# Retention attention in a decoder kernel: y's two parts turned by plain transposes and added on VectorE, head mean taken out of the value weights on chip

## The chip, the cores and the metric

One Trainium2 chip, all 8 cores. A batch row of 512 tokens is worked on by two cores, each of which gives one half of the tokens; the cores exchange nothing. The metric is the device time in microseconds of the slowest core.

## The reference

```python
def group_norm(y, g, b):
    yh = y.reshape(y.shape[0], y.shape[1], HEADS, HEAD)
    mu = jnp.mean(yh, axis=-1, keepdims=True)
    var = jnp.var(yh, axis=-1, keepdims=True)
    yh = (yh - mu) * jax.lax.rsqrt(var + EPS)
    return yh.reshape(y.shape) * g + b
def msr(x, Wq, Wk, Wv, Wg, Wo, gg, gb, D):
    q, k, v = (x @ Wq), (x @ Wk), (x @ Wv)      # each reshaped to (b, s, HEADS, HEAD)
    scores = jnp.einsum('bnhd,bmhd->bhnm', q, k) * D
    y = jnp.einsum('bhnm,bmhd->bnhd', scores, v).reshape(b, s, H)
    y = group_norm(y, gg, gb)
    return jax.nn.silu(x @ Wg) * y @ Wo
for i in range(2):
    ret = msr(layer_norm(x), Wq[i], Wk[i], Wv[i], Wg[i], Wo[i], gg, gb, D) + x
    x = gelu(layer_norm(ret) @ W1[i] + b1[i]) @ W2[i] + b2[i] + ret
```

H is 512, with 8 heads of 64; FF is 2048; the sequence is 512. After these two layers follow a quantised expert layer and a gated MLP with a router, which the change leaves alone but for the names of some semaphores. D is a causal decay mask.

The mean of y over a head's 64 columns is linear in v, so y - mean(y) is what one gets from value weights whose columns, per head, have their mean taken out.

## The kernel before

Everything is float32 in and out. Each large product is made of three products of rounded halves (`split_product`, L201 to L203): high by high, high by low, low by high. So each weight chunk has to be split on chip into a rounded high part and a low remainder before TensorE can use it.

A layer has four chunks of attention weights and four of FFN weights. An attention chunk `g` is 2048 columns per partition: q, k, v, g of 512 each. Two chunks are in SBUF at a time (`rawA`, `WA`, index `g % 2`). Columns 0 to 1023 are split by GpSimd (high L1608, low L1637), columns 1024 to 2047, v and g, by ScalarE (high, L841) and VectorE (low, `w_in` at L1075; the helper `low` records all such subtractions at L1075).

A layer's attention is eight items (`ITEMS`): a chunk (two heads) by a half of the sequence, in the order chunk 0 and 1 first half, 0 and 1 second half, 2 and 3 first half, 2 and 3 second half. Item `n` is software-pipelined over two or more steps, written out by hand in `attn_item` of each engine; each engine works strictly in the order of its list, with semaphores between engines. What matters here, in item i, for the y of item i - 1:

- TensorE: keys and values in rows (`kv_rows`), q (`role`), `values(n - 1)` that gives y turned, with a high and a low part of v side by side, in PSUM bank 4; `key_turn(n)`; half of the output product of n - 2; `sum_turn(n - 1)`; the other half; `scores(n)`; `key_state` where the half is the first; g; `turn_back(n - 1)`.
- ScalarE: `k_rows` (L888), in items 0, 3, 4 and 7 the `split_in` of a chunk (L841), q's high part (L894), v's high part (L896), `y_copy(n - 1)` (L879) of bank 4 to `yT`, k's high part (L875), then `y_square(n - 1)` (L883), the high parts of the masked scores (L918), silu of g (L924), `y_affine` (L864), `gated_hi` (L871).
- VectorE: v decayed (L1234), q's low part, `split_in` in items 3 and 4 (L1075; in item 0 after k), k's low part, one output row block added (L1206, odd items), `y_sum(n - 1)` (L1180, L1182), a second output row block, masking (L1213), `sum_state` (L1223, first halves), `y_scale(n - 1)` (L1188), masking, low parts, `gate` (L1194), `gated_low`.
- GpSimd: in items 3, 4 and 7 (and 0 in layer 1) the first half of a chunk's split (L1608, L1637), low parts of v (L1650) and k, the power -1/2 of the variance (`y_pow`, L1612), a low part of the scores (L1643).

`sum_turn` (L436) is where y comes back to rows: for two token tiles and two heads, `yT` (its 128 partitions are the 64 high and the 64 low rows of y) is the stationary operand and a constant of 128x64 is the moving one: two stacked identities minus 1/64. One float32 matmul thus turns y, adds its two parts and takes out the mean. The trace has two passes for each of the four. `turn_back` (L443) turns the normalised y again by two transposes.

The last y of a layer runs through the first FFN item. In item 7 `sum_turn` comes after the scores, together with the transposes of the layer norm (L329). At the start `first_split_in` splits chunk 0 on ScalarE (L834, L835) and VectorE, ahead of the first turned x. SyncE's queue issues all loads in one fixed order; the chunk after next is loaded once its place in `rawA` has been split.

## Time and profile before

| what | value |
|---|---|
| device time, median of 3 runs (lowest to highest) | 527.64 us (525.38 to 528.77) |
| the profiled execution: its own time | 528.93 us |
| its span on the slowest core (core 1) | 527.1 us |
| spans of the other cores | 522.0 to 524.6 us |
| busy: TensorE, VectorE, GpSimd, ScalarE | 95%, 69%, 46%, 39% |
| chain that ended last: TensorE, VectorE, GpSimd, issue | 70%, 10%, 7%, 7% |
| attention of layer 0 and 1, about | 16 to 113 us, 204 to 300 us |

All rows further down are of core 1, the slowest. Times in them count from the start of its span. Busy time of matmuls is modelled, since they are pipelined: a group of eight passes is best read from first start to last end.

### The profile page before, as it was taken

The numbers are of one execution on the slowest core, as the hardware profiler recorded it, in microseconds if no ns is written. First come the engines' busy times: TensorE is split into PE (matmuls) and PEld (weight loads), VectorE is DVE, ScalarE is ACT, GpSimd is POOL, SyncE is SP. The second block draws the span as 40 slices with busy tenths as digits, with TensorE's granted clock in tenths as the row PEclk, the third lists the DMA queues.
The fourth block names the chain that finished last, engine by engine and source line by source line (L and its number), as shares of the span: only waits on it lengthen the run. The fifth ranks groups of instructions, "written<-read, shape, count | busy, mean of one in ns | idle before, by whom it ended". The sixth has DMA issues, their size and how long they took to land.

```text
span 527.1 us, 8820 instructions; the slowest of 8 cores (522.0 to 527.1 us)
## 1 busy us (share of the span) xinstructions
PE 500.5 (95%) x3520; PEld 442.7 (84%) x3520; DVE 363.5 (69%) x578; ACT 207.8 (39%) x395; POOL 240.6 (46%) x178
## 2 busy tenths in 40 slices
PE   6799999999999999999999899999999889999997
PEld 2598999888999988989999899999986446999996
DVE  5847666769656265767666786587587984698883
ACT  2344545473433123454545644144431631343220
POOL 1512763583463264226725742642554601565750
PEclk9889999999999999999999999999999999899999
DMA  8502302424222020022006283212023000243611
GB/s 221 207 1 101 101 1 64 176 82 160 81 81 99 21 80 1 1 77 103 24 0 240 87 304 131 80 58 103 1 81 119 1 1 1 75 161 126 240 41 40
DMA packets 10344, 47.07 MB, mean 89 GB/s; under 512 B 1728, under 2 KB 2112, under 8 KB 5952
## 3 DMA queue, kind: packets, MB, share of 16 engines
q1 hardware_dynamic: 10016, 46.42, 24.7%
q8 instruction: 28, 0.46, 0.4%
q10 hardware_dynamic: 288, 0.09, 0.1%
q14 instruction: 12, 0.10, 0.1%
HBM read 45.99 MB, written 0.52 MB: 88 GB/s over the span
## 4 chain that ended last, share of the span: by engine, by line
PE 70%; DVE 10%; POOL 7%; issue 7%; ACT 3%; DMA 2%; SPq 0%; POOLq 0%; ACTq 0%; DVEq 0%
PE bank L201 21%; PE bank L203 20%; PE bank L202 20%; PE bank L393 2%; PE bank L436 2%; DMA raw_in<-wa_attn_dram 2%; POOL ffn_hidden L1608 1%; POOL w_in L1637 1%; PE bank L420 1%; POOL w_in L1628 1%; POOL y_rstd L1612 1%; PE bank L380 1%; PE bank L443 1%; POOL rstd L1617 1%; POOL w_in L1608 1%
## 5 line engine op out<-in xcount | busy, mean ns | idle before, releaser
L201 PE MATMUL bank<-x_turned,w_in 128*128 128x256 f32 x528 | 152.6, 289 | 0.4 <-issue 0.4
L203 PE MATMUL bank<-x_turned,w_in 128*128 128x256 f32 x528 | 150.6, 285 | 0.0
L202 PE MATMUL bank<-x_turned,w_in 128*128 128x256 f32 x528 | 150.5, 285 | 0.0
L201 PEld LDWEIGHTS bank<-x_turned,w_in 128*128 128x128 f32 x528 | 102.2, 194 | 2.7 <-ACT x_turned L1049 0.9
L202 PEld LDWEIGHTS bank<-x_turned,w_in 128*128 128x128 f32 x528 | 102.4, 194 | 0.9
L1608 POOL TENSOR_TENSOR ffn_hidden<-hidden,one 128x512 fp32r<-128x512 f32 x41 | 49.8, 1217 | 115.1 <-ACT hidden L961 77.3
L203 PEld LDWEIGHTS bank<-x_turned,w_in 128*128 128x128 f32 x528 | 102.3, 194 | 0.0
L1075 DVE TENSOR_TENSOR ffn_hidden<-hidden,ffn_hidden 128x512 fp32r<-128x512 f32 x41 | 55.5, 1362 | 47.7 <-POOL ffn_hidden L1608 47.7
L201 PE MATMUL bank<-w_out,ffn_hidden 128*128 128x512 f32 x164 | 64.6, 394 | 0.0
L202 PE MATMUL bank<-w_out,ffn_hidden 128*128 128x512 f32 x164 | 64.1, 391 | 0.0
L203 PE MATMUL bank<-w_out,ffn_hidden 128*128 128x512 f32 x164 | 63.9, 390 | 0.0
L1637 POOL TENSOR_TENSOR w_in<-raw_in,w_in 128x1024 fp32r<-128x1024 f32 x24 | 62.5, 2603 | 1.9
L961 ACT ACTIVATE hidden<-bank,params 128x256 f32<-128x256 f32 x64 | 30.2, 474 | 71.3 <-PE bank L203 71.2
L1608 POOL TENSOR_TENSOR w_in<-raw_in,one 128x1024 fp32r<-128x1024 f32 x24 | 45.9, 1913 | 11.0 <-DMA raw_in<-wa_attn_dram 7.8
L1075 DVE TENSOR_TENSOR w_in<-raw_in,w_in 128x1024 fp32r<-128x1024 f32 x24 | 45.4, 1896 | 2.2 <-ACT w_in L841 1.7
L847 ACT ACTIVATE w_out<-raw_out 128x1024 fp32r<-128x1024 f32 (+2 forms) x25 | 30.0, 1201 | 32.3 <-PE bank L203 32.3
L201 PE MATMUL bank<-w_in,x_turned 128*128 128x256 f32 x128 | 37.7, 295 | 1.3 <-DVE x_turned L1075 1.1
L1075 DVE TENSOR_TENSOR w_out<-raw_out,w_out 128x1024 fp32r<-128x1024 f32 (+2 forms) x27 | 37.6, 1391 | 1.9 <-ACT w_out L847 1.8
L203 PEld LDWEIGHTS bank<-w_out,ffn_hidden 128*128 128x128 f32 x164 | 30.8, 188 | 6.6
L202 PE MATMUL bank<-w_in,x_turned 128*128 128x256 f32 x128 | 36.2, 282 | 0.0
L203 PE MATMUL bank<-w_in,x_turned 128*128 128x256 f32 x128 | 36.2, 282 | 0.0
L201 PEld LDWEIGHTS bank<-w_out,ffn_hidden 128*128 128x128 f32 x164 | 30.9, 188 | 6.0 <-issue 0.4
(231 smaller groups left out, 921.0 us busy)
## 6 DMA issues: line engine op xcount, KB each, us to landing
raw_in<-wa_mlp_dram SPq DMA_DIRECT2D x9, 1024.0 KB, 5.4
raw_in<-wa_attn_dram SPq DMA_DIRECT2D x8, 1024.0 KB, 5.1
raw_in<-wa_ffn_dram SPq DMA_DIRECT2D x8, 1024.0 KB, 7.5
raw_out<-wb_ffn_dram SPq DMA_DIRECT2D x8, 1024.0 KB, 5.3
raw_out<-wb_mlp_dram SPq DMA_DIRECT2D x9, 512.0 KB, 3.2
raw_out<-wb_attn_dram SPq DMA_DIRECT2D x8, 256.0 KB, 2.7
quant_area_attn<-quant_w_dram SPq DMA_DIRECT2D x1, 1024.0 KB, 7.5
quant_area_attn<-x_rows_dram SPq DMA_DIRECT2D x1, 1024.0 KB, 10.6
```

Of the source, the lines that this page charges most:

```text
L201: pe.matmul(out_, wh, vh, start=start, stop=False)
L202: pe.matmul(out_, wh, vl, start=False, stop=False)
L203: return pe.matmul(out_, wl, vh, start=False, stop=stop)
L380: mm = pe.matmul(bank[4][:, 0:4 * HEAD], kR[:, part, t, :], v, start=(t, part) == (0, 0), stop=(t, part) == (HT - 1, 1))
L393: mm = pe.matmul(bank[2 + r][:, j * HALF:HALF + j * P], kT[rows, n % 2, kp, keys], qT[rows, n % 2, qp, rest], start=(kp, qp) == (0, 0), st ...
L420: mm = pe.matmul(o[:, rest], vH[:, n % 2, t, r, :, :].rearrange("p s n -> p (s n)"), S_diag[:, r, 0, cols], start=t == 0 and h == 0, stop= ...
L436: mm = pe.matmul(bank[5][:, at_:at_ + HEAD], yT[:, r, t * P:(t + 1) * P], centre[:, :], start=True, stop=True)
L847: act.activation(WB[:, g % 2, 0, 0:n], rawB[:, g % 2, 0:n], ACT.Copy).then_inc(s["wb_hi"], 1)
L961: act.activation(hid[:, ft, :], bank[ft][:, 0:HALF], ACT.Gelu_apprx_tanh, bias=b1[:, l * CHUNKS + c, ft:ft + 1]).then_inc(s["f_gelu"], 1)
L1075: return dve.tensor_tensor(dst, full, f(hi), ALU.subtract)
L1608: return pool.tensor_tensor(hi, full, one[:, 0:1].to_broadcast([P, n]), ALU.mult)
L1637: pool.tensor_tensor(WA[:, g % 2, 1, 0:WSPLIT], rawA[:, g % 2, 0:WSPLIT], f(WA[:, g % 2, 0, 0:WSPLIT]), ALU.subtract).then_inc(s["wa_lo_fi ...
```

## The change

`sum_turn` does four plain transposes of `yT` against the identity, each of 128 columns, into the whole of bank 5. A new function `y_add` on VectorE adds the two halves of each by a reduction over the pair and writes y to `yn` in SBUF. `y_square` and `y_scale` read `yn` in place of bank 5. The mean is taken out of the value weights: `centre_values` on VectorE, for each of the eight attention chunks, sums the 64 columns of each of the 8 blocks of v in `rawA` (step 0) and adds -1/64 of the sum to them (step 1), before ScalarE's `split_in` of that chunk, which waits for it. The constant, its load and its set-up are dropped (`MASKS`, the number of loads waited for, goes from 6 to 5). The waits of `combine` use one semaphore instead of four.

```diff
@@ tensor: sum_turn @@
                 if n:
                     pe.wait_ge(s["gated_low"], n)
-                else:
-                    pe.wait_ge(s["centre_set"], 1)
                 for t in range(HT):
                     for r in range(2):
-                        at_ = (t * 2 + r) * HEAD
-                        mm = pe.matmul(bank[5][:, at_:at_ + HEAD], yT[:, r, t * P:(t + 1) * P], centre[:, :], start=True, stop=True)
+                        at_ = (t * 2 + r) * P
+                        mm = pe.transpose(bank[5][:, at_:at_ + P], yT[:, r, t * P:(t + 1) * P], ident[:, :])
                 mm.then_inc(s["a_summed"], 1)
@@ sync @@
-                             (ident2[:, :], consts[:, P:P + HEAD]), (mask[:, 0:HALF], consts[:, P + HEAD:P + HEAD + HALF]),
+                             (mask[:, 0:HALF], consts[:, P + HEAD:P + HEAD + HALF]),
@@ scalar: first_split_in, split_in, y_square @@
                 act.activation(WA[:, 0, 0, 0:WSPLIT], rawA[:, 0, 0:WSPLIT], ACT.Copy).then_inc(s["wa_hi_first"], 1)
+                act.wait_ge(s["v_centred"], 2)
                 act.activation(WA[:, 0, 0, WSPLIT:2048], rawA[:, 0, WSPLIT:2048], ACT.Copy).then_inc(s["wa_hi_rest"], 1)
...
                 act.wait_ge(s[f"raw_in{g % 2}"], 16 * (g // 2 + 1))
+                if g < WEIGHT_CHUNKS and g // CHUNKS % 2 == 0:
+                    act.wait_ge(s["v_centred"], 2 * attn_number(g) + 2)
...
-                act.wait_ge(s["a_summed"], n + 1)
-                act.activation(ysq[:, :, :].rearrange("p j n -> p (j n)"), bank[5][:, 0:HALF], ACT.Square).then_inc(s["y_squared"], 1)
+                act.wait_ge(s["y_added"], n + 1)
+                act.activation(ysq[:, :, :], y_both, ACT.Square).then_inc(s["y_squared"], 1)
@@ vector @@
+            def centre_values(g, step):
+                a = attn_number(g)
+                v = rawA[:, g % 2, WSPLIT:WSPLIT + KT * P].rearrange("p (j n) -> p j n", n=HEAD)
+                if step == 0:
+                    dve.wait_ge(s[f"raw_in{g % 2}"], 16 * (g // 2 + 1))
+                    if a:
+                        dve.wait_ge(s["v_centred"], 2 * a)
+                    dve.tensor_reduce(value_sums[:, :], v, AX.X, ALU.add).then_inc(s["v_centred"], 1)
+                else:
+                    dve.wait_ge(s["v_centred"], 2 * a + 1)
+                    dve.scalar_tensor_tensor(out=v, in0=value_sums[:, :].unsqueeze(2).to_broadcast([P, KT * 2, HEAD]), scalar=-1.0 / HEAD,
+                                             in1=v, op0=ALU.mult, op1=ALU.add).then_inc(s["v_centred"], 1)
+            def centre_both(g):
+                centre_values(g, 0)
+                centre_values(g, 1)
             def first_split_in():
+                centre_both(0)
                 dve.wait_ge(s["wa_hi_first"], 1)
...
+            def y_add(n):
+                dve.wait_ge(s["a_summed"], n + 1)
+                if n:
+                    dve.wait_ge(s["a_turned"], n)
+                dve.tensor_reduce(y_both, y_turned[:, :, :, :].rearrange("p j s n -> p j n s"), AX.X, ALU.add).then_inc(s["y_added"], 1)
...
                 dve.tensor_tensor(yn[:, :, :].rearrange("p t (r n) -> p (t r) n", r=2),
-                                  bank[5][:, 0:HALF].rearrange("p (j n) -> p j n", n=HEAD),
+                                  y_both,
                                   yrs[:, :].unsqueeze(2).to_broadcast([P, 4, HEAD]), ALU.mult).then_inc(s["y_normed"], 1)
@@ vector: attn_item @@
                 low(qT[:, n % 2, 1, :], bank[1][:, 0:HALF], qT[:, n % 2, 0, :]).then_inc(s["q_low"], 1)
+                if n == 0:
+                    centre_values(1, 0)
...
                 low(kT[:, n % 2, 1, :], bank[0][:, 0:HALF], kT[:, n % 2, 0, :]).then_inc(s["k_low"], 1)
+                if n == 0:
+                    centre_values(1, 1)
...
-                if n == 0:
-                    dve.tensor_scalar(centre[:, :], ident2[:, :], -1.0 / HEAD, None, ALU.add).then_inc(s["centre_set"], 1)
...
                 if i == NI - 1:
                     ln_rows(2 * l + 1, 0)
                     mask_scores(n, 0)
                     mask_scores(n, 1)
+                    y_add(n - 1)
                 if 1 <= i < NI - 1:
+                    y_add(n - 1)
                     y_sum(n - 1)
...
                 if i >= 2:
                     gated_low(n - 1)
+                if i in (2, 3):
+                    centre_both(chunk_of(2 * l, i))
@@ vector: ffn_item @@
+                if i in (5, 6) and not last:
+                    centre_both(chunk_of(2 * l + 2, i - 5))
                 if i < 2:
                     add_out(n - 1 + i, "a_out", "a_added")
                 if i == 0:
+                    y_add(n)
                     y_sum(n)
```

## Rows read from the trace of the kernel before

**Rows 1.** The page, part 1: busy us and share of the span, per engine.

```profile
PE 500.5 (95%) x3520; PEld 442.7 (84%) x3520; DVE 363.5 (69%) x578; ACT 207.8 (39%) x395; POOL 240.6 (46%) x178
```

**Rows 2.** Waits of TensorE, 32 to 115 us (us in total, times, longest).

```profile
PE bank L443 <- DVE y_rows L1188: 1.7, 2, 1.2
```

**Rows 3.** Timeline of TensorE: start us, busy us, line, operation, tiles, count.

```profile
59.33 1.01 PE L436 MATMUL bank<-centre_stacked,y_parts 128*128 128x64 f32 x8
63.39 0.38 PE L443 MATMUL bank<-ident,y_rows 128*128 128x128 f32 x2
...
106.25 1.05 PE L329 MATMUL bank<-ident,x_rows 128*128 128x128 f32 x8
```

**Rows 4.** Timeline of item 3 on VectorE, ScalarE and GpSimd.

```profile
58.02 2.01 DVE L1075 TENSOR_TENSOR w_in<-raw_in,w_in 128x1024 fp32r<-128x1024 f32 x1
...
59.95 0.41 DVE L1075 TENSOR_TENSOR attn_work<-bank,attn_work 128x256 fp32r<-128x256 f32 x1
...
60.88 0.41 DVE L1180 TENSOR_REDUCE y_square_sums<-y_squares 128x4 f32<-128x256 f32 x1
...
62.60 0.42 DVE L1188 TENSOR_TENSOR y_rows<-bank,y_rstd 128x256 f32<-128x256 f32 x1
...
60.38 0.39 ACT L883 ACTIVATE y_squares<-bank 128x256 f32<-128x256 f32 x1 [0.92 <-PE bank L436]
...
61.56 1.01 POOL L1612 TENSOR_TENSOR y_rstd<-y_var_eps,minus_half 128x4 f32<-128x4 f32 x1 [0.93 <-DVE y_var_eps L1182]
```

**Rows 5.** Timeline of items 2, 4 and 5: scaling of y, sum, back-turn.

```profile
51.67 0.42 DVE L1188 TENSOR_TENSOR y_rows<-bank,y_rstd 128x256 f32<-128x256 f32 x1
...
52.53 0.38 PE L443 MATMUL bank<-ident,y_rows 128*128 128x128 f32 x2
...
74.18 0.42 DVE L1188 TENSOR_TENSOR y_rows<-bank,y_rstd 128x256 f32<-128x256 f32 x1
...
74.72 0.38 PE L443 MATMUL bank<-ident,y_rows 128*128 128x128 f32 x2
...
82.55 0.42 DVE L1180 TENSOR_REDUCE y_square_sums<-y_squares 128x4 f32<-128x256 f32 x1 [0.29 <-ACT y_squares L883]
...
85.62 0.39 PE L443 MATMUL bank<-ident,y_rows 128*128 128x128 f32 x2
```

**Rows 6.** Ends of items 2 and 3, and VectorE's idle time before f_low.

```profile
54.87 0.42 DVE L1075 TENSOR_TENSOR y_gated_parts<-bank,y_gated_parts 128x256 fp32r<-128x256 f32 x1 [0.45 <-ACT y_gated_parts L871]
...
54.58 1.89 POOL L1608 TENSOR_TENSOR w_in<-raw_in,one 128x1024 fp32r<-128x1024 f32 x1
...
56.10 1.05 ACT L841 ACTIVATE w_in<-raw_in 128x1024 fp32r<-128x1024 f32 x1
58.59 0.60 ACT L879 ACTIVATE y_parts<-bank 128x512 f32<-128x512 f32 x1 [0.64 <-PE bank L420]
...
69.44 0.60 ACT L879 ACTIVATE y_parts<-bank 128x512 f32<-128x512 f32 x1 [0.33 <-PE bank L420]
...
L1075 DVE TENSOR_TENSOR ffn_hidden<-hidden,ffn_hidden 128x512 fp32r<-128x512 f32 x41 | 55.5, 1362 | 47.7 <-POOL ffn_hidden L1608 47.7
```

**Rows 7.** Groups of instructions by line (busy us, mean ns, idle before).

```profile
L1348 DVE TENSOR_REDUCE quant_scales<-quant_w_turned 128x1 f32<-128x512 f32 x4 | 2.6, 681 | 2.9 <-ACT quant_w_turned L979 2.9
...
L904 ACT ACTIVATE attn_work<-k_rows 128x256 fp32r<-128x256 f32 x8 | 3.3, 408 | 0.0
```

**Rows 8.** VectorE beside GpSimd (timeline), and a 2 us stretch (windows).

```profile
115.06 0.98 DVE L1182 SCALAR_TENSOR_TENSOR y_var_eps<-y_square_sums,decays 128x4 f32<-128x4 f32 x1
...
113.63 2.39 POOL L1637 TENSOR_TENSOR w_in<-raw_in,w_in 128x1024 fp32r<-128x1024 f32 x1
...
20.13 2.00 DVE L1575 CAST ident_bf<-ident 128x128 bf16<-128x128 f32 x1
...
19.70 2.36 POOL L1637 TENSOR_TENSOR w_in<-raw_in,w_in 128x1024 fp32r<-128x1024 f32 x1
...
24.00:26.00 2.00, 1.81 (x13) 1.73 (x14) 1.18 (x2) 0.83 (x1) 0.69 (x1) 0.50 0.03 8
```

## What I expected before the run

> **What bounds the kernel now.** I read the page's busy times first: TensorE is busy 500.5 us, 95% of the span [rows 1], so an edit that takes passes off TensorE can pay, and one that makes TensorE wait costs in full. Then the waits of TensorE in the attention part of layer 0: the longest is for the back-turn of y (L443), which waits for VectorE's y_rows twice, 1.7 us in all [rows 2]; it is item 1 and item 7 that wait, so there the chain of small steps already sets the time, and TensorE's own work does not. Then the timeline of single items. In items 2 to 6 TensorE does not wait at all: the back-turn, at 52.53, 63.39, 74.72 and 85.62 [rows 3, 5], comes every 10.9 to 11.3 us and starts the moment TensorE gets to it. The question is how much room the y chain has in these items. The reader is to see it in item 3: the last of the DVE rows, the scaling of y, ends at 62.60 + 0.42 = 63.02, and the back-turn starts at 63.39 [rows 3, 4]. The room is 0.37 us.
>
> **TensorE's saving.** L436 is eight passes for four matmuls, 1.01 us [rows 3]. A transpose is one pass: two take 0.38 and eight take 1.05 us [rows 3], so four take 0.38 + 2 x 0.112 = 0.60, and the change saves 1.01 - 0.60 = 0.41, or four passes at 0.112 = 0.45 us. I take 0.45, since neighbouring instructions close up by whole passes. 16 items make 7.2 us, if all of it reaches the end.
>
> **What the y chain gains in length.** Before: turn (PE), square (ACT), sum and eps (DVE), power (POOL 1.01 us), scale (DVE), back-turn (PE). Now an addition on DVE stands between turn and square. It reads 512 elements per partition; reductions of 128x512 take 681 ns [rows 7]. No row has such an order of operands out of PSUM, so I bound it by the 128x256 reduction below (0.41, y_square_sums) and by the 128x1024 pass over w_in above (2.01) [rows 4], and take 0.68, the row with the same number of elements. A handover costs some 0.05 to 0.1 us (60.38 + 0.39 = 60.77 to 60.88 [rows 4]).
> The square and the scaling read SBUF in place of PSUM. The row for an ACT copy from SBUF of that size says 408 ns, the square out of PSUM 390 [rows 4, 7]: 0.02 us, which I drop.
> The Trainium skill, "VectorE: DVE Perf Modes", section on the TRN2 errata, gives ScalarE 52 cycles more from SBUF than from PSUM, which is an estimate of 0.04 us per square; over the six items where the chain decides, that would add 0.3 us where the rows add 0.1.
>
> Item by item, times of layer 0:
> - Items 2 and 6. DVE has room before the sum. Turn 0.45 earlier, addition and handover 0.75 later: the scaling ends 0.3 later, 51.67 + 0.42 + 0.33 = 52.42, against a back-turn before at 52.53 [rows 5]. TensorE arrives at 52.08 and waits 0.4. Net -0.06 each: the saving is eaten.
> - Item 3. DVE is the late one: it does the w_in split (until 60.03), q and k, and an addition of the output, and is free only at 60.88, where the sum started [rows 4]. The earlier turn is worth nothing. Addition 60.88 to 61.56, square to 62.0, sum at 62.05: 1.17 later. The scaling ends 63.02 + 1.17 = 64.19, the back-turn starts at 64.24 in place of 63.39: +0.85.
> - Item 4. DVE has no output to add here, so its addition of y's parts follows k at once and moves the sum by 0.7 only. The scaling (74.18 to 74.60) stood behind the state's sum, which needs TensorE and comes earlier by what TensorE saves; the power ends by about 74.06, the scaling at 74.5. Back-turn 74.5 for 74.72 [rows 5]: -0.2.
> - Item 5. DVE was free 0.29 before 82.55 [rows 5], at 82.26. Addition, square, sum at 83.35: 0.8 later, of which gaps further down give back 0.2. Back-turn +0.6.
> - Items 1 and 7 and the last item, done in the first FFN item: the chain set the time already; item 1's square waits for ACT in any case. 7 and the FFN item get +0.25 together.
>
> Sum for a layer: -0.06 + 0.85 - 0.2 + 0.6 - 0.06 + 0.25 = 1.4; two layers 2.8 us slower, where 7.2 us of passes were taken away.
>
> **The centring.** Eight chunks, each a reduction over 512 columns (0.68 [rows 7]) and a scalar_tensor_tensor over 512. No row has that in SBUF; by its elements I give it the same 0.68, with 0.41 (256 elements) and 2.01 (1024, beside POOL) as bounds [rows 4]. That is 1.4 us a chunk, 11 us of DVE in all. By place:
> - Chunks 4 and 5 (of layer 1) stand in FFN items 5 and 6, where DVE idles 47.7 us before the f_low instructions over the FFN and MLP items [rows 6]: 0. That the two chunks have landed by then I take from the order of the loads (issued once the chunks of FFN items 3 and 4 are split). If that cover were gone it would be 1.4 us each.
> - Chunk 1 sits in item 0, around k's split: the reduction fits in DVE's wait for ACT, and the second half is done while TensorE runs scores. 0.
> - Chunks 2 and 3 (of each layer) stand at the end of DVE's items 2 and 3. There POOL is splitting weights. A DVE instruction with two SBUF operands does not run beside it: the small scalar_tensor_tensor at 115.06 took 0.98 us and ended with POOL's L1637, which began at 113.63 [rows 8]; w_in at 58.02 took 2.01. So in item 2: y_gated_parts is done at 54.87 + 0.42 = 55.29, reduction until 55.95, then a wait for POOL's L1608 (54.58 + 1.89 = 56.47 [rows 6]), centred at 57.15. Three things are behind it: v_decayed on DVE, for which TensorE's turn of the keys has room; ACT's split_in (56.10 before [rows 6]), which now waits for v_centred, 1.05 later, with q_hi, v_hi and y_copy behind it. y_copy had 0.64 us of room in item 3, 0.33 in item 4 [rows 6], q_hi waited for TensorE anyway, so y_copy slips by some 0.15; and POOL's L1637, pushed to 57.15, holds DVE's w_in split until 59.5, so that it ends 0.65 later. k's low part is then 0.6 later, DVE free at 61.5 in place of 60.88. Item 3 becomes +1.5 in place of +0.85.
> - Item 4 repeats it with the smaller room: the turn itself starts 0.35 to 0.4 late, k is 0.6 late. -0.2 becomes +0.5.
> That is 1.35 per layer, 2.7 in all. If no collision came, it would be near 0; if POOL's second instruction ran ahead of the waiting DVE one, 2.4 more in each of four items.
> - Chunk 0, at the start. DVE gets 1.4 us more, ACT's second copy waits for it: x_turned is about 0.95 later. On the slowest core DVE stands afterwards behind POOL anyway: the ident_bf copy took 2.00 us, from 20.13 to the end of POOL's L1637 (19.70 + 2.36) [rows 8]. It must only be issued before 22.06, which it is. 0 here, with bounds of -2.7 (this core's matmuls ran at 0.50 of the clock, that is at 1.2 GHz, at 24 to 26 us after idle time before 24 [rows 8]; without that, the twelve passes of scores, twelve of g and four of state take half) and +3 (another core falls behind).
> - The dropped load (ident_stacked), the centre constant (one DVE instruction in item 0) and the renamed semaphores of combine(): 0; none is waited for.
>
> **Sum.** 2.8 + 2.7 + 0 = 5.5 us. The profiled execution took 528.93 us with a span of 527.1; it would take 534.4. The median shown is 1.3 below the profiled one, so 527.64 + 5.5 = 533.1 us.
>
> **Rivals.**
> 1. The centring is covered (the scalar_tensor_tensor does not wait, y_copy's room takes the rest): 527.64 + 2.8 = 530.4. For it: 0.64 us of room in item 3. Against it: 0.33 in item 4, and the 0.98 us row. Chance 0.23.
> 2. Other side: the chain stays ahead of the back-turn. If addition plus handover added less than 0.37 + 0.45 us also in items 3 and 5, items 2 to 6 would keep 0.45 each: 10 x 0.45 = 4.5, 523.1; with the waits of items 1 and 7 gone too, 520.4. It decides at how late DVE reaches the addition in item 3. Against it: DVE had no idle before 60.88. Chance 0.12, of which 0.06 for more than 1%.
> 3. POOL overtakes the waiting DVE instruction, or the start slips on the slowest core: 3 to 9.6 us on top, 536 to 543. Chance 0.18.
> 4. My forecast, 531.5 to 535.5: 0.47.
>
> **Numbers.** One per cent, about what a measurement tells from no change, is 5.3 us: above 532.9 is slower, below 522.4 faster. Slower: 0.6 of case 4 and case 3, 0.46. Faster: 0.06, and 0.02 for what I have not seen. The rest, 0.46, within 1%. The range takes in cases 1 and 4 and the near part of 3, and the bound where the start gains: 528 to 538.
>
> **What would show it.** In the profile after: four passes at the turn, near 0.6 us; the addition near 0.68; TensorE waiting for y_rows at L443's transposes in items 2 to 6, longest in item 3 (1.4) and some 6 us over the ten items, where before only items 1 and 7 waited; the scalar_tensor_tensor at the end of item 2 stretched to over a microsecond, and the ACT split_in of items 3 and 4 waiting for it; items 3, 4 and 5 longer than before, 2 and 6 not. I am wrong if the back-turn does not wait, if the addition takes 0.4, or if ten item periods shorten by 0.45.

## The result, and the profile after

The changed kernel takes 533.82 us, median of 4 runs (533.52 to 534.10), against 527.87 us for the kernel before (4 runs, 525.38 to 528.77). The ratio is 1.0120, with a 95% interval of 1.0094 to 1.0146: about 6 us or 1.2% slower, with the whole interval above 1. Some executions on all 8 cores are slower whatever the kernel, with the cores of one die at a lower granted clock; every median below leaves them out. The profiled execution took 533.72 us with a span of 531.8 on core 5. Line numbers moved: the turn is now L438, the back-turn L445, the addition L1205, the squares L888, their sum L1211, the scaling L1219, the centring L1148 and L1151, a VectorE low part L1080.

The page's busy line, of the kernel after:

```profile
PE 496.9 (93%) x3456; PEld 435.1 (82%) x3456; DVE 383.8 (72%) x609; ACT 209.0 (39%) x395; POOL 244.8 (46%) x178
```

TensorE has less to do than before [rows 1], and the kernel is longer: its share fell to 93%. The groups by line (count, busy time, mean ns, idle before them), of the kernel after, core 5:

```profile
L1205 DVE TENSOR_REDUCE y_rows<-bank 128x256 f32<-128x512 f32 x16 | 11.0, 685 | 2.3 <-PE bank L438 2.2
L438 PE MATMUL bank<-ident,y_parts 128*128 128x128 f32 x64 | 10.1, 279 | 1.1 <-DVE y_gated_parts L1080 0.8 <-ACT y_parts L884 0.3
L1219 DVE TENSOR_TENSOR y_rows<-y_rows,y_rstd 128x256 f32<-128x256 f32 x16 | 8.5, 529 | 6.0 <-POOL y_rstd L1652 5.8
```

Four passes per item where there were eight, and an addition of 0.685 us. The waits of TensorE for y in the attention of layer 0, 28 to 122 us, of the kernel after (engine, line, releaser: total us, times, longest):

```profile
PE bank L445 <- DVE y_rows L1219: 5.5, 7, 1.4
```

Before, that wait was 1.7 us in two places [rows 2]; now it is 5.5 in seven. The back-turns of items 2 to 5, timeline of TensorE, kernel after, core 5 (start, duration):

```profile
52.42 0.44 PE L445 MATMUL bank<-ident,y_rows 128*128 128x128 f32 x2 [0.28 <-DVE y_rows L1219]
64.77 0.44 PE L445 MATMUL bank<-ident,y_rows 128*128 128x128 f32 x2 [1.22 <-DVE y_rows L1219]
76.22 0.44 PE L445 MATMUL bank<-ident,y_rows 128*128 128x128 f32 x2
87.59 0.44 PE L445 MATMUL bank<-ident,y_rows 128*128 128x128 f32 x2 [0.75 <-DVE y_rows L1219]
```

Before they came at 52.53, 63.39, 74.72 and 85.62 [rows 3, 5]. The differences of such starts are a sharp measure. They agree between cores of one run to a few hundredths of a microsecond, whatever happened at the start, except in four runs where TensorE's granted clock fell on some cores, so I read every experiment by them. This table gives them for layer 0 in us (column "3" is from the back-turn of item 2 to that of item 3), each from one core of the run named (names without the leading number):

| kernel | 2 | 3 | 4 | 5 | 6 | 7 | FFN | sum |
|---|---|---|---|---|---|---|---|---|
| before | 11.10 | 10.87 | 11.34 | 10.91 | 10.41 | 14.56 | 7.73 | 76.9 |
| after | 11.09 | 12.33 | 11.44 | 11.37 | 10.42 | 14.67 | 7.92 | 79.2 |
| y_only | 11.09 | 11.99 | 11.10 | 11.37 | 10.42 | 14.68 | 7.92 | 78.6 |
| centring_only | 11.11 | 11.22 | 11.70 | 10.91 | 10.41 | 14.56 | 7.73 | 77.6 |
| four_more_passes | 11.08 | 12.32 | 11.71 | 11.32 | 10.42 | 14.81 | 7.91 | 79.6 |
| y_add_twice | 11.69 | 12.94 | 12.04 | 11.97 | 11.02 | 14.83 | 7.99 | 82.5 |
| add_out_later | 11.09 | 11.75 | 11.44 | 10.92 | 10.43 | 14.69 | 7.92 | 78.2 |
| chunk2_early | 11.08 | 11.99 | 11.45 | 11.37 | 10.43 | 14.70 | 7.92 | 78.9 |

Layer 1 repeats each row within 0.1 us, but for two: item 3 of centring_only is 10.91 there and its sum 77.4, and item 4 of y_add_twice is 12.04 or 12.98, by core and layer (the reason stands with that run). From the first back-turn to the last of layer 1 it is 263.86 us before and 268.65 after: 4.8 us of the 6 lie here. The timeline of item 3, kernel after, core 5:

```profile
54.74 1.88 POOL L1648 TENSOR_TENSOR w_in<-raw_in,one 128x1024 fp32r<-128x1024 f32 x1
55.79 1.39 DVE L1151 SCALAR_TENSOR_TENSOR raw_in<-value_column_sums,raw_in 128x512 f32<-128x512 f32 x1
56.70 2.75 POOL L1677 TENSOR_TENSOR w_in<-raw_in,w_in 128x1024 fp32r<-128x1024 f32 x1
57.57 1.06 ACT L846 ACTIVATE w_in<-raw_in 128x1024 fp32r<-128x1024 f32 x1 [1.42 <-DVE raw_in L1151]
59.27 1.26 DVE L1080 TENSOR_TENSOR w_in<-raw_in,w_in 128x1024 fp32r<-128x1024 f32 x1
59.74 0.66 PE L438 MATMUL bank<-ident,y_parts 128*128 128x128 f32 x4 [0.30 <-ACT y_parts L884]
61.39 0.68 DVE L1205 TENSOR_REDUCE y_rows<-bank 128x256 f32<-128x512 f32 x1
62.10 0.42 ACT L888 ACTIVATE y_squares<-y_rows 128x256 f32<-128x256 f32 x1 [2.13 <-DVE y_rows L1205]
62.55 0.42 DVE L1211 TENSOR_REDUCE y_square_sums<-y_squares 128x4 f32<-128x256 f32 x1 [0.48 <-ACT y_squares L888]
63.24 1.01 POOL L1652 TENSOR_TENSOR y_rstd<-y_var_eps,minus_half 128x4 f32<-128x4 f32 x1 [2.11 <-DVE y_var_eps L1213]
64.28 0.43 DVE L1219 TENSOR_TENSOR y_rows<-y_rows,y_rstd 128x256 f32<-128x256 f32 x1
```

The turn is done at 60.40, but VectorE gets to the addition only at 61.39: the early turn buys nothing. From there the chain runs without a gap to the back-turn at 64.77.

### The profile page after: what moved, and what is told of

Same layout as the page of the kernel before. It is cut to its first block, busy times and chain, and to the rows that moved or that the text cites. A ratio compares the mean times of both kernels' runs of the same rounds, so it can differ in the third digit from the quotient of the medians.

```text
span 531.8 us, 8743 instructions; the slowest of 8 cores (527.9 to 531.8 us)
## 1 busy us (share of the span) xinstructions
PE 496.9 (93%) x3456; PEld 435.1 (82%) x3456; DVE 383.8 (72%) x609; ACT 209.0 (39%) x395; POOL 244.8 (46%) x178
## 4 chain that ended last, share of the span: by engine, by line
PE 55%; DVE 19%; POOL 10%; issue 9%; ACT 5%; DMA 2%; SPq 0%; POOLq 0%; ACTq 0%; DVEq 0%
PE bank L202 17%; PE bank L204 16%; PE bank L203 16%; POOL y_rstd L1652 3%; DMA raw_in<-wa_attn_dram 2%; DVE w_in L1080 2%; POOL w_in L1677 1%; DVE y_rows L1205 1%; POOL ffn_hidden L1648 1%; DVE raw_in L1151 1%; POOL w_in L1648 1%; DVE y_square_sums L1211 1%; ACT y_squares L888 1%; POOL w_in L1668 1%; DVE y_rows L1219 1%
## 5 line engine op out<-in xcount | busy, mean ns | idle before, releaser
L1648 POOL TENSOR_TENSOR ffn_hidden<-hidden,one 128x512 fp32r<-128x512 f32 x41 | 51.1, 1249 | 114.3 <-ACT hidden L966 76.5
L1080 DVE TENSOR_TENSOR ffn_hidden<-hidden,ffn_hidden 128x512 fp32r<-128x512 f32 x41 | 56.2, 1382 | 44.3 <-POOL ffn_hidden L1648 44.3
L1677 POOL TENSOR_TENSOR w_in<-raw_in,w_in 128x1024 fp32r<-128x1024 f32 x24 | 63.8, 2660 | 1.9
L1648 POOL TENSOR_TENSOR w_in<-raw_in,one 128x1024 fp32r<-128x1024 f32 x24 | 45.9, 1911 | 12.5 <-DMA raw_in<-wa_attn_dram 9.3
L1080 DVE TENSOR_TENSOR w_in<-raw_in,w_in 128x1024 fp32r<-128x1024 f32 x24 | 42.4, 1765 | 2.1 <-ACT w_in L846 2.0
L1080 DVE TENSOR_TENSOR w_out<-raw_out,w_out 128x1024 fp32r<-128x1024 f32 (+2 forms) x27 | 37.5, 1390 | 1.8 <-ACT w_out L852 1.8
```

Source lines behind the costliest of these rows:

```text
L1080: return dve.tensor_tensor(dst, full, f(hi), ALU.subtract)
L1648: return pool.tensor_tensor(hi, full, one[:, 0:1].to_broadcast([P, n]), ALU.mult)
L1677: pool.tensor_tensor(WA[:, g % 2, 1, 0:WSPLIT], rawA[:, g % 2, 0:WSPLIT], f(WA[:, g % 2, 0, 0:WSPLIT]), ALU.subtract).then_inc(s["wa_lo_fi ...
```

## The experiments

Three questions: does the loss lie in y's chain, in the centring, or in both; where does the centring cost; and can an order of work keep TensorE's saving? Kernels of one group ran with the kernel before beside them: 528.05 us in the first group, 527.48, 527.59 and 527.27 in the others. The ratios are to that. Differences from the kernel after the change go across groups, so under 1 us I trust the periods of the table more than the medians.

### The two halves of the change, each alone

`y_only` takes every centring out of the kernel after, and ScalarE's waits for it, so y keeps its head mean:

```diff
-                centre_both(0)
...
-                if n == 0:
-                    centre_values(1, 0)
...
-                if n == 0:
-                    centre_values(1, 1)
...
-                if i in (2, 3):
-                    centre_both(chunk_of(2 * l, i))
-                if i in (5, 6) and not last:
-                    centre_both(chunk_of(2 * l + 2, i - 5))
```

> The kernel after the change without any centring of the value weights, so the mean of a head is not taken out of y at all; everything else stays. It measures the new order of the item end alone (four transposes, one addition by VectorE). If the chain from the turn to the back-turn loses about 1.4 us per layer, as the sum of the prediction has it for that part, the time is 2.8 us above the kernel before, near 530.7 us. Rival: the transposes lie on the path and their saving is kept in full: 7 us below the kernel before, near 520.5 us. Rival: all of the loss is in this part: about 6 us above, as after the change, near 533.8 us. In the trace: item 3's back-turn should wait less than the 1.2 us it waits after the change, if part of that wait came from the centring.

Measured: 530.72 us, ratio 1.0050 (1.0032 to 1.0067), so 2.7 us; by the table 1.65 per layer, 3.3 in all. The first theory holds, with the term a little too small by the periods. But the last sentence of the expectation missed: TensorE's wait in item 3 is 1.23 us, as after the change.

`centring_only` is the kernel before with these same calls put in and its double turn kept.

> The kernel before, with the centring of the value weights put in where the change has it, and the old double turn of y with its centring matrix kept (so the mean is taken out twice, which alters nothing in what is computed). If centring costs by itself what it costs in the changed kernel, the time is 2.7 us above the kernel before, near 530.6 us. Rival: it costs only in company, since the old item end leaves VectorE 0.7 us more per item: 0 to 1.4 us above, near 528.5 us. With the run that has the new item end alone it shows whether the two losses add up to the 6 us of the whole.

Measured: 530.55 us, ratio 1.0047 (1.0030 to 1.0065), so 2.5 us. In the table it is 0.7 us in layer 0 and 0.4 in layer 1: items 3 and 4 by 0.35 each, and 0.04 only in item 3 of layer 1. So most of this kernel's 2.5 us is not in the items. From the first back-turn to the last, `y_only` is 3.4 us longer than the kernel before, `centring_only` 1.1 and the whole change 4.8: the two halves nearly add up.

`no_mid_centring` keeps only chunks 0 and 1 of both layers centred (the semaphore counts follow):

```diff
-                if i in (2, 3):
-                    centre_both(chunk_of(2 * l, i))
```

> The kernel after the change without the centring of chunks 2 and 3 of both attention layers (the ends of items 2 and 3), so half of the value weights keep their mean; chunks 0 and 1 of both layers are centred as before. If the centring at these two places costs what the prediction has (1.35 us per layer) and that of the start and in the FFN costs nothing, the time is 2.7 us below that of the full change, near 531.1 us, and the same as with no centring at all. Rival: the start or the FFN carries part of the cost: it stays above the kernel with no centring by over 0.7 us. Rival: centring is covered everywhere: same time as the full change, 533.8 us.

Measured: 531.63 us, ratio 1.0066 (1.0048 to 1.0085). Its items equal those of `y_only` to 0.02 us in both layers, so the centring of chunks 2 and 3 costs 79.24 - 78.57 = 0.67 us per layer, 1.3 in all, half of what I had. (The medians, of different groups, are 2.2 us apart.) And it stays 0.9 us above `y_only`: the rival. The intervals of the two ratios overlap, but the spans of all cores and executions average 527.2 us in `y_only` and 528.3 here, with a scatter of 0.4 from one execution to the next, so the difference is there. The two differ in chunks 0 and 1 only, and the FFN's stretch from the last back-turn of layer 0 to the first of layer 1 is 110.1 us in both. That leaves the start.

I compare cores whose mean granted clock was 1.00 from 10 to 28 us, and of these the one with the earliest first back-turn: 37.24 us before, 37.20 in `y_only`, 38.69 after, 38.67 in `centring_only`. Such cores reach from 37.2 to 39.4 us in the two kernels without centring and from 38.7 to 39.4 in the two with it, so 1.5 us holds for the earliest cores and less for the others. First `y_only`, core 4:

```profile
21.79 1.23 DVE L1077 TENSOR_TENSOR w_in<-raw_in,w_in 128x1024 fp32r<-128x1024 f32 x1 [0.83 <-ACT w_in L843]
21.58 1.01 POOL L1650 TENSOR_TENSOR in_rstd<-in_var_eps,minus_half 128x4 f32<-128x4 f32 x1
23.58 0.72 POOL L1684 TENSOR_TENSOR attn_work<-k_rows,attn_work 128x256 fp32r<-128x256 f32 x1
24.45 0.71 PE L384 MATMUL bank<-attn_work 128*128 128x256 f32 x4 [0.81 <-POOL attn_work L1684]
```

and the kernel after, core 4:

```profile
21.37 1.20 DVE L1151 SCALAR_TENSOR_TENSOR raw_in<-value_column_sums,raw_in 128x512 f32<-128x512 f32 x1
23.75 1.47 DVE L1080 TENSOR_TENSOR w_in<-raw_in,w_in 128x1024 fp32r<-128x1024 f32 x1 [1.19 <-ACT w_in L846]
21.98 1.46 POOL L1662 TENSOR_TENSOR in_rstd<-in_var_eps,minus_half 128x4 f32<-128x4 f32 x1
24.10 1.70 POOL L1696 TENSOR_TENSOR attn_work<-k_rows,attn_work 128x256 fp32r<-128x256 f32 x1
25.95 0.71 PE L384 MATMUL bank<-attn_work 128*128 128x256 f32 x4 [1.83 <-POOL attn_work L1696]
```

The centring of chunk 1 lies on GpSimd's power (1.46 in place of 1.01 us), and VectorE's split of chunk 1, now 2 us later, lies on GpSimd's low part of k (1.70 in place of 0.72). TensorE's key_state waits for that and comes 1.50 us later, which is the whole difference between these two cores at the first back-turn. This is read from two timelines; no run centres chunk 0 or chunk 1 alone. Cores at a lower mean clock in that stretch are late anyway: 41.44 us (clock 0.85) before, 41.34 (0.86) after. So the slowest core of the profiled execution shows nothing of it, and the median of many shows 0.9.

### Is TensorE's saving or VectorE's addition on the path?

`four_more_passes` gives TensorE back what it saved, though ahead of the scores and not at the turn:

```diff
                 pe.wait_ge(s["k_low"], n + 1)
+                for _ in range(4):
+                    pe.transpose(bank[1][:, HALF:HALF + P], ident[:, :], ident[:, :])
```

> The kernel after the change with four more transposes of the identity on TensorE in each attention item, behind its wait for k_low (they write a part of a bank that nobody reads): TensorE's saving of about 0.45 us per item is given back, VectorE's addition stays. If TensorE's saving goes into its wait for y_rows in items 3, 4, 5 and 7 (its waits there are 0.5 to 1.2 us), only the items without such a wait get longer: about 1.6 us in all, near 535.4 us. Rival: TensorE's passes are on the path in every item: 16 x 0.45 = 7 us, near 541 us. Rival: TensorE waits everywhere: no change.

Measured: 534.84 us, ratio 1.0126 (1.0106 to 1.0145). From first to last back-turn it is 1.15 us longer than after the change, for 64 more passes or 7.2 us of TensorE. Only item 4 (+0.27) and item 7 (+0.14) grew, and 0.5 between the layers; in items 3 and 5 TensorE's wait for y_rows shrank from 1.2 and 0.7 to 0.7 and 0.3 instead. Six of the 7.2 us that the change saves go into a wait.

`y_add_twice` lengthens the chain instead:

```diff
+                dve.tensor_reduce(y_again..., y_turned..., AX.X, ALU.add)
                 dve.tensor_reduce(y_both, y_turned..., AX.X, ALU.add).then_inc(s["y_added"], 1)
```

> The full change with VectorE's addition of y's parts made twice (the first result goes to a tile that nobody reads), which lengthens the chain by about 0.6 us and leaves TensorE alone. If this chain sets every item in which TensorE waits for y_rows (items 1, 2, 3, 5, 6, 7 and the first of the FFN, in both layers), the time rises by 14 to 16 times 0.6, about 9 us, to 543 us. Rival: the addition is covered where the wait is short (items 2 and 6): 5 us. Rival: the addition lies beside other work: no difference.

Measured: 541.06 us, ratio 1.0253 (1.0229 to 1.0276), 7.2 us above the kernel after by the medians. Items 2 to 6 grow by 0.60 us each (item 4 by 1.5 where it is 12.98), items 7 and the FFN's by 0.16 and 0.07 only. So VectorE's addition counts one to one in five of the seven periods, also in item 4, where the back-turn itself has no wait, and also where the wait was 0.28 us; the 9 us that I expected had items 7 and FFN in it.

The other 0.94 us of item 4, where it is 12.98, are not VectorE's. At the end of item 3 TensorE now waits 1.8 us for y_rows, and behind this wait its granted clock fell on some cores. On core 0 it was 0.50 from 64 to 66 us, which is the 1.2 GHz level; on core 1 it stayed at 1.00 through the same item, and item 4 is 12.04 there. It fell in 9 of the 16 cases (8 cores, two layers).

### Orders that take the losses away one by one

`add_out_later` moves the first residual addition of the odd items behind y's addition:

```diff
-                if 2 <= i < NI - 1:
-                    add_out(n - 2, "a_out", "a_added", (0,))
...
                     y_add(n - 1)
+                    if i >= 2:
+                        add_out(n - 2, "a_out", "a_added", (0,))
                     y_sum(n - 1)
```

> The full change, with VectorE's first addition to the residual in the odd items (0.67 us) moved from in front of the addition of y's parts to behind it, where VectorE waits 0.48 us for ScalarE's squares. Nothing is left out. If the chain from k_low over the addition of y to the back-turn sets items 3 and 5, each of them gets 0.5 us shorter: 2 us in all, near 531.8 us, and TensorE waits 0.7 us for y_rows in item 3 in place of 1.2. Rival: TensorE or another chain is just behind: under 0.5 us of difference.

Measured: 531.25 us, ratio 1.0074 (1.0051 to 1.0096). Items 3 and 5 are 0.58 and 0.45 us shorter, 1.03 per layer, as expected, and the wait in item 3 is 0.64. VectorE's place in its list before the addition is what is late.

`chunk2_early` puts chunk 2's centring into two waits of VectorE in item 1, where GpSimd does not work:

```diff
+                if i == 1:
+                    centre_values(chunk_of(2 * l, 2), 0)
                 dve.wait_ge(s["k_hi"], n + 1)
...
                     y_add(n - 1)
+                    if i == 1:
+                        centre_values(chunk_of(2 * l, 2), 1)
-                if i in (2, 3):
+                if i == 3:
                     centre_both(chunk_of(2 * l, i))
```

> The full change, with the centring of chunk 2 moved from the end of item 2, where GpSimd works on its own part of the next weights and the second half took 1.39 us, into two waits of VectorE in item 1 (1.2 and 1.5 us long). Chunk 3 stays. If chunk 2's centring holds item 3 up by 0.35 us per layer (so much longer item 3 is than in the kernel with no centring), the time is 0.7 us below the full change, near 533.1 us, and ScalarE's cast of chunk 2 no longer waits for it. Rival: the delay comes from GpSimd's own work and not from the centring: same time.

Measured: 532.99 us, ratio 1.0101 (1.0078 to 1.0124). Item 3 goes from 12.33 to 11.99, exactly its length without centring. The second half there, from `chunk2_early`, core 0:

```profile
35.46 0.68 DVE L1151 SCALAR_TENSOR_TENSOR raw_in<-value_column_sums,raw_in 128x512 f32<-128x512 f32 x1
```

0.68 us where it is alone, 1.39 beside GpSimd: the price was in the place.

`start_order` moves VectorE's split of chunk 1 behind the masks of item 0.

```diff
-                if i == 0:
+                if i == 0 and l:
                     split_in(chunk_of(2 * l, SPLIT_IN_AT[i]))
...
                 if n == 0:
+                    split_in(chunk_of(0, SPLIT_IN_AT[0]))
                     input_rows(HT, resid(1), range(HT))
```

> The full change, with VectorE's split of chunk 1 in the very first item moved from in front of the masks and the sum of the state to behind them (both centrings of the start stay where they are). Nothing is left out. The centring of chunk 1 made that split wait for ScalarE's cast, and the masks queued behind it came later than without centring (the state was summed at 26.8 us in place of 25.2). If this is what centring costs at the start (the first back-turn of undisturbed cores at 38.7 us in place of 37.2), the time is 1 to 1.5 us below the full change, near 532.6 us. Rival: the cost of the start lies in chunk 0's centring, ahead of the first product: no difference.

Measured: 540.16 us, ratio 1.0235 (1.0215 to 1.0255), 6.3 us worse than the change. TensorE's waits from 10 to 46 us, core 2:

```profile
PE bank L202 <- DVE w_in L1080: 4.2, 1, 4.2
```

TensorE needs chunk 1 for item 1 before the masks. The periods of the items are those of the kernel after; all of the loss lies ahead of the first back-turn, which comes at 43.1 us on this core and up to 47.1 on others (38.7 to 41.3 after the change). Behind the wait the granted clock was 0.50 from 28 to 34 us, and passes came every 0.21 us in place of 0.12. The order I had wanted to mend was the better one; neither theory had looked at what the moved instruction serves.

`turn_back_later` moves the back-turn of items 2 to 7 behind the first 12 passes of the next product:

```diff
                         mm = split_product(pe, o, hl(XT, k, cols), ...)
+                    if t == 0 and between is not None:
+                        turn_back(between)
...
-                if i >= 1:
+                if i == NI - 1:
                     turn_back(n - 1)
```

> The full change, with one thing moved on TensorE: in items 2 to 7 it turns y back in the middle of the next product for keys and values (behind its first 12 passes, about 1.4 us of its work later) and no longer at the end of the item. Nothing is left out. If what the change lost in the attention items is TensorE standing still for y_rows, this wait (per layer 0.3, 1.2, 0.7 and 0.3 us in the traces) goes, and with it the four saved passes per item start to count: between 2 and 4 us per layer off, so 526 to 530 us in place of 533.8. Rival: the wait only moves, to TensorE's wait for v_decayed or k_low, since VectorE's order in the item is what sets the pace: within 1 us of the full change. Rival: the later gate holds VectorE up and it becomes slower by 1 us or more.

Measured: 533.50 us, ratio 1.0107 (1.0083 to 1.0131): the rival "the wait only moves". From the last back-turn of layer 0 to that of layer 1 (which are not moved) it is 188.6 us in place of 189.4. The profiled execution was the fastest of six, 531.19 us, so these periods flatter the kernel. The waits for y_rows are gone from items 2 to 6 and others have come, TensorE in layer 0, core 1:

```profile
PE bank L440 <- ACT y_parts L886: 1.8, 2, 1.0
PE bank L202 <- DVE x_turned L1082: 1.6, 2, 0.9
PE bank L447 <- DVE y_rows L1221: 1.5, 2, 1.0
```

Item 4 became 12.5 us, 1.1 longer. The centring of chunk 3 is in its way, timeline of the same core:

```profile
65.14 1.10 DVE L1153 SCALAR_TENSOR_TENSOR raw_in<-value_column_sums,raw_in 128x512 f32<-128x512 f32 x1
66.32 1.06 ACT L848 ACTIVATE w_in<-raw_in 128x1024 fp32r<-128x1024 f32 x1 [1.99 <-issue]
68.16 0.58 ACT L886 ACTIVATE y_parts<-bank 128x512 f32<-128x512 f32 x1
68.80 0.66 PE L440 MATMUL bank<-ident,y_parts 128*128 128x128 f32 x4 [1.04 <-ACT y_parts L886]
```

It is about half of the cause: in `all`, next, this centring stands elsewhere, and item 4 is 12.0 us there, still 0.5 above the 11.44 of the kernel after. On three cores the granted clock fell at item 2 of a layer; on core 6 it was 0.56 to 0.58 from 40 to 44 us, and item 2 took 11.4 us in place of 10.1.

`all` puts the moves together, with chunks 1 and 3 centred elsewhere too; this is what it has beside the moves above.

```diff
+                if i == 3:
+                    centre_values(chunk_of(2 * l, 3), 0)
                 dve.wait_ge(s["q_hi"], n + 1)
...
+                if i == 3:
+                    centre_values(chunk_of(2 * l, 3), 1)
                 if i >= 1:
                     gate(n - 1)
...
             input_stats(HT, resid(1), range(HT))
-            dve.tensor_copy(identb[:, :], ident[:, :]).then_inc(s["ident_copied"], 1)
+            centre_both(1)
```

> The full change with five things moved and nothing left out: TensorE's back-turn of items 2 to 7 into the next product (as in the run before), VectorE's first residual addition behind the addition of y's parts, the centring of chunk 1 into the place of the cast of the identity (which goes to the end of item 0), that of chunk 2 into item 1, that of chunk 3 into item 3 (reduction in its wait for the queries, second half ahead of the gate). With the back-turn moved alone, item 4 got 1.1 us longer because ScalarE's cast of chunk 3 waited until 66.3 us for VectorE's centring and TensorE then 1.0 us for y_parts. If the losses are the chain over the addition, the centring of chunks 2 and 3, and that of chunk 1 at the start, they go together: 533.8 less 1.5 (back-turn), 2.5 to 4 (chunk 3), 0.7 (chunk 2), 0 to 1 (residual addition) and 1 (start), so 526 to 528 us, about the kernel before. Rival: ScalarE's and VectorE's order behind the gate keep the items where they are: 531 us or more.

Measured: 530.66 us, ratio 1.0058 (1.0040 to 1.0076), 3.2 us below the change, but not the 526 to 528 of the first theory. On two cores (2 and 6) the clock fell at item 2 here too, for 0.8 and 0.9 us. Its control is the kernel before with the two moves that concern y:

```diff
+                    if t == 0 and between is not None:
+                        turn_back(between)
...
-                if 2 <= i < NI - 1:
-                    add_out(n - 2, "a_out", "a_added", (0,))
...
                     y_sum(n - 1)
                 if 2 <= i < NI - 1:
-                    add_out(n - 2, "a_out", "a_added", (1,))
+                    add_out(n - 2, "a_out", "a_added")
```

> The kernel before with the two moves that concern y: TensorE's back-turn of items 2 to 7 into the next product, VectorE's first residual addition behind the sum of the squares. Nothing is left out. In the kernel before TensorE doesn't wait for y_rows in items 2 to 6, so there is nothing to win there: within 1 us of 527.9 us. Rival: the moves help by themselves, whatever item end is used: 2 us or more below the kernel before; the gain that they gave the changed kernel would then not speak for the addition as the cause. Rival: the later gate costs 1 us or more.

Measured: 530.27 us, ratio 1.0051 (1.0034 to 1.0069): the second rival. The kernel before has no wait that the later back-turn could remove, and from the back-turn of item 5 to that of item 7 it loses 0.8 us per layer (10.42 + 14.00 = 24.4, against 10.41 + 14.56 less the 1.35 by which the earlier one is moved, 23.6). So with this order the change, its centrings moved, costs next to nothing (530.66 against 530.27), and the order itself costs 2.7 us, of which the periods show 1.6.

`best` keeps the back-turn in place in items 1 and 6 and puts VectorE's split of items 3 and 4 behind y's addition.

```diff
-                kv_rows(g, h, i in (0, 2), n - 2 if i >= 2 else None)
+                kv_rows(g, h, i in (0, 2), n - 2 if 3 <= i < NI - 1 else None)
...
-                if i == NI - 1:
+                if i in (1, NI - 2, NI - 1):
                     turn_back(n - 1)
...
                     y_add(n - 1)
+                    if i in (3, 4):
+                        split_in(chunk_of(2 * l, SPLIT_IN_AT[i]))
```

> The run with all five moves, with two corrections and nothing left out. First, the back-turn stays at the item's end for the first and the sixth y (ends of items 1 and 6) and moves only for the four between. In the kernel before, moved likewise, the stretch from the fifth back-turn to the seventh had got 0.8 us longer per layer, and that up to the second 0.1 to 0.2 us. Second, in items 3 and 4 VectorE's split of the next weights goes behind the addition of y's parts, since TensorE waited there up to 0.9 us for k_low, which stood behind that split. By these numbers: 530.7 less 1.2 to 1.8 for the first, less 0.5 to 1.5 for the second, so 527.5 to 529 us. Rival for the second: the split behind the addition delays the sum of the squares, and the wait comes back as one for y_rows, so that items 3 and 4 stay as long: 529.4 us. For a version faster than the kernel before (527.7 us) both would have to bring more than that.

Measured: 530.75 us, ratio 1.0063 (1.0048 to 1.0077): no gain. The first correction brought 0.4 us per layer (8.93 + 14.69 = 23.6 in place of 9.93 + 14.06 = 24.0), and the second 0.5 up to the third back-turn; but item 4 lost 0.6 where it is shortest (12.6 in place of 12.0), not by the expected wait for y_rows but by a collision. Core 1 of that run:

```profile
71.52 1.80 DVE L1082 TENSOR_TENSOR w_in<-raw_in,w_in 128x1024 fp32r<-128x1024 f32 x1
72.19 1.71 POOL L1701 TENSOR_TENSOR attn_work<-k_rows,attn_work 128x256 fp32r<-128x256 f32 x1
74.05 1.00 PE L386 MATMUL bank<-attn_work 128*128 128x256 f32 x4 [1.63 <-POOL attn_work L1701]
```

And item 4 is 12.6 us in one layer only on seven of the eight cores; in the other it is 14.1. Behind the wait of 1.63 us TensorE's granted clock fell. Windows of the same core (stretch; its length; busy us and count of TensorE, weight loads, VectorE, ScalarE and GpSimd; then the clock, DMA share, GB/s):

```profile
72.00:74.00 2.00, 0.41 (x10) 0.27 (x6) 1.97 (x4) 0.06 (x1) 1.90 (x2) 1.00 0.00 0
74.00:76.00 2.00, 1.95 (x10) 1.98 (x11) 1.20 (x4) 0.49 (x1) 1.01 (x1) 0.57 0.03 8
76.00:78.00 2.00, 2.00 (x12) 2.00 (x12) 1.22 (x3) 0.36 (x2) 0.00 (x0) 0.58 0.00 0
```

Core 6 had the same collision and a wait of 1.64 us, kept a clock of 1.00 and has 12.6 us in both layers. So the collision costs 0.6 us by itself and 1.5 more where the clock falls behind it. Without that 1.5 the kernel would be at 529.2 us by my estimate (530.75 - 1.5), close to the 529.4 of the expectation's rival, and still no faster than the kernel before.

No version that I ran is faster than the kernel before.

## Why the prediction came out as it did

The forecast was 533.1 us and the runs gave 533.82, but three terms of the sum were off: the chain by +0.5 us, the centring of chunks 2 and 3 by -1.4 and the start by +0.9. They cancel: the direction rests on costs that the runs bear out, and that the number came so close was luck.

- **TensorE's saving, 0.45 per item, lost.** Held. Four passes stand in the groups, and `four_more_passes` shows that giving back 7.2 us of them costs 1.15 from the first back-turn to the last.
- **The addition, 0.68, on the path.** Held: 0.685, and `y_add_twice` shows 0.60 per item more for a second one.
- **The y chain, 1.4 per layer, 2.8 in all.** Mis-sized: 1.65 and 3.3. By item (`y_only` less before): item 2 -0.01 (-0.06 said), item 3 +1.12 (+0.85), item 4 -0.24 (-0.2), item 5 +0.46 (+0.6), item 6 +0.01 (-0.06), 7 and FFN +0.31 (+0.25). The step that failed is item 3, where I let the chain start from VectorE's old place. In item 2 VectorE's scaling is later by what TensorE waits there, 0.28, and so is all that follows, GpSimd's weight split too: 54.58 - 52.53 = 2.05 us after the back-turn before [rows 5, 6], 54.56 - 52.24 = 2.32 in `y_only` (its back-turn is at 52.24 on core 5). VectorE's w_in split waits for that. So the 0.28 us that looked harmless in item 2 comes back in item 3: 0.85 + 0.27 = 1.12. That this is the way it takes is read from the timelines and was not tried by a run of its own.
- **The centring of chunks 2 and 3, 1.35 per layer, 2.7 in all.** The collision held; its further course and its size did not: 0.67 and 1.3. The second half was stretched to 1.39 as worked out (55.79 to 57.18, against 57.15 said), and ScalarE's cast waited 1.42 for it. But I had GpSimd's second instruction pushed to 57.15; it began at 56.70, right behind the first, and only took 2.75 in place of 2.40. Then VectorE's own split came late enough to overlap it little and took 1.26 in place of the 2.21 that it takes without centring:

Timeline of item 3 in `y_only`, core 5:

```profile
56.53 2.40 POOL L1665 TENSOR_TENSOR w_in<-raw_in,w_in 128x1024 fp32r<-128x1024 f32 x1
57.80 2.21 DVE L1077 TENSOR_TENSOR w_in<-raw_in,w_in 128x1024 fp32r<-128x1024 f32 x1
60.86 0.68 DVE L1201 TENSOR_REDUCE y_rows<-bank 128x256 f32<-128x512 f32 x1
```

  So what passes on is the 0.35 us by which GpSimd's instruction grew: both kernels end VectorE's split 1.08 us after GpSimd's second instruction, at 60.53 against 60.01, of which 0.18 is there since the back-turn of item 2. It is 0.34 in item 4 as well, where I had 0.7.
- **Chunks 0 and 1 at the start, 0.** This step failed: 0.9 us by the medians, 1.5 between the earliest cores at full clock. "The second half is done while TensorE runs scores" looked at TensorE alone; GpSimd was at work there too, and GpSimd's low part of k is what TensorE waits for next. It was the same collision that I had priced at chunks 2 and 3, not looked for at chunk 1.
- **FFN, chunks 4 and 5, 0.** Held: 110.1 us between the layers before and after.
- **The square, no more for SBUF.** The Trainium skill, "VectorE: DVE Perf Modes", section on the TRN2 errata, gives ScalarE 52 cycles more from SBUF, which I had turned into an estimate of 0.04 us; the median square took 418 ns in place of 385, 0.033 us more, so the trace lies between my 0.02 and the estimate from the page. It is not what made item 3 longer than forecast: from the start of the addition to the back-turn `y_only` takes 64.24 - 60.86 = 3.38 us there, and the forecast had 3.36.

The measured terms are 3.3 (chain) + 1.3 (chunks 2 and 3) + 0.9 (start) = 5.5 us of the 6. The first two are read from periods and the third from medians, and the rest is within the scatter of the medians.

What I said would show it did: waits in items 2 to 6, longest in item 3 (1.22; 1.4 said). But over the ten items they sum to 2 x (0.28 + 1.22 + 0.75 + 0.27) = 5.0, and item 4 has none (I had "items 2 to 6"): VectorE is late there too, as `y_add_twice` shows, but TensorE had by then been held up ahead of the turn, where its weight load waited 0.4 us for y_parts.

## What to carry to other kernels

Work taken off the busiest engine is worth only what its waits leave of it: of 7.2 us saved, 6 became a wait, because the same edit put 0.68 us into the one chain that TensorE waits for at the end of each item. Before moving work onto an idle share of another engine, find its slot: VectorE was idle for 31% of the span, and the instruction cost 0.68 us in one slot and 1.39 in another, plus what it did to GpSimd. And a wait that looks too short to matter shifts every engine's list behind it; look for it in the next item. A long wait of TensorE can cost more than its length, since the clock may fall behind it: where one core of a run has a longer period than another, read the granted clock of that stretch before blaming the edit.

## What the runs showed of the hardware that I had not expected

- The hold-up between VectorE and GpSimd works both ways and is paid by whoever is waited for: GpSimd's low part of k took 0.72 us alone and 1.70 beside VectorE's split, its weight split 2.40 and 2.75.
- TensorE's granted clock stayed at 1.00 in the attention items of the kernels before and after from 40 us on, with waits of up to 1.4 us. Behind waits of 1.8 us in `y_add_twice` and 1.6 us in `best` it fell to the 1.2 GHz level on some cores and not on others, and cost 0.94 and 1.5 us each time.
- The scaling of y took 423 to 427 ns in all 16 items of the kernel before, with its first operand in PSUM, also in the FFN item, where it starts beside a GpSimd copy, timeline of the kernel before:

```profile
117.10 1.04 POOL L1608 TENSOR_TENSOR ffn_hidden<-hidden,one 128x512 fp32r<-128x512 f32 x1
117.16 0.42 DVE L1188 TENSOR_TENSOR y_rows<-bank,y_rstd 128x256 f32<-128x256 f32 x1 [1.12 <-POOL y_rstd L1612]
```

  With both operands in SBUF its median is 426 ns as well, but in the FFN item of each layer it took three times as long beside the same copy (the mean of 529 ns comes from these two), timeline of the kernel after:

```profile
119.24 1.04 POOL L1648 TENSOR_TENSOR ffn_hidden<-hidden,one 128x512 fp32r<-128x512 f32 x1
119.31 1.25 DVE L1219 TENSOR_TENSOR y_rows<-y_rows,y_rstd 128x256 f32<-128x256 f32 x1 [1.12 <-POOL y_rstd L1652]
```

  The move of an operand from PSUM to SBUF thus cost 0.8 us where it met GpSimd, in an item where the prediction had only counted the reading of the square. How much of the FFN item's 0.19 us comes from it was not tried.
